# An identity transpose in every empty pause of a recurrence's TensorE stream

## The edit

In each of a step's two pauses TensorE transposes the identity (128x128, f32) into columns 256 to 383 of a PSUM bank, wherever `turned` has no real transpose. Nobody reads those columns: in the first pause they are in the second bank of p, in the second one in the last bank of y, both written beyond the slots that the step uses. The transposes wait for nothing and release nothing. A chunk of 64 steps gets 96 of them, the recurrence 1536.

```diff
+                def occupy(piece):
+
+                    unread = (p_bank[1], y_bank[NG - 1])[piece][:, 2 * P:3 * P]
+                    nc.tensor.transpose(unread, ident[:, :], ident[:, :])
+
                 def step(pair, a, t):
...
                     def turned(piece):
                         for at, k in TOK_AT.items():
                             if t in (at, at + 1):
-                                turn_tokens(pair * 2 + (a + 2), k, 2 * (t - at) + piece)
+                                return turn_tokens(pair * 2 + (a + 2), k, 2 * (t - at) + piece)
                         for e, at in enumerate(ROWS_AT):
                             if t in (at, at + 1):
-                                turn_rows(pair * 2 + a, e, 2 * (t - at) + piece)
+                                return turn_rows(pair * 2 + a, e, 2 * (t - at) + piece)
+                        occupy(piece)
```

## What the kernel has to compute

```python
# x: (8, 1024, 512); adj: (1024, 1024), used as W1; f32
h = jnp.maximum(_layernorm(x), 0.0)
# first part: a recurrence over T = 1024 tokens
def step(memory, token):
    h = jnp.concatenate([token, memory], axis=-1)
    h = jax.nn.gelu(h @ W1.T + b1, approximate=False)
    proposed = h @ W2.T + b2
    g = jax.nn.sigmoid(proposed)
    memory = memory * (1.0 - g) + proposed * g
    return (memory, memory)
x = x + scan(step, zeros, h over time)
# second part: per batch, two causal kernels of similarity, applied to v
h = jnp.maximum(_layernorm(x), 0.0)
x = x + (w_l * K_l + (1 - w_l) * K_g) @ (h W_V^T) @ W_O^T
```

## Where the time went without the edit

| | |
|---|---|
| Time, median of 3 | 6601.44 us |
| The profiled execution's own time | 6602.74 us, span 6601.0 us |
| Mean granted clock of TensorE | 0.689 |
| PE busy | 6139.3 us (93%), 146092 instructions |
| PEld busy (weight loads) | 4962.6 us (75%), 146092 instructions |
| DVE busy | 4856.6 us (74%) |
| ACT busy | 2691.4 us (41%) |
| The step's 131072 short matmuls | 179 to 181 ns each, overlapping |

### Profiler output for the unedited kernel

The page is one execution under the profiler, slowest core; times in us unless marked ns, Lnnn a source line. Parts: engine busy times, 40 slices in busy tenths (PEclk is TensorE's granted clock), DMA queues, the critical chain, the costliest instruction groups (busy, mean ns, idle before and its releaser), DMA issues. The chain is left out here.

```text
span 6601.0 us, 347077 instructions
## 1 busy us (share of the span) xinstructions
PE 6139.3 (93%) x146092; PEld 4962.6 (75%) x146092; DVE 4856.6 (74%) x26672; ACT 2691.4 (41%) x11278; POOL 231.8 (4%) x1036
## 2 busy tenths in 40 slices
PE   5999999999999999999999999999996999999999
PEld 4888888888888888888888888888884555555555
DVE  6777777777877777777778777777774765556667
ACT  1444444444444444444444444444442333333333
POOL 0000000000000000000000000000000000000000
PEclk6656565666656565655556665656566999999999
DMA  2000000000000000000000000000001110100111
GB/s 68 11 17 11 17 20 11 17 11 17 11 20 11 17 11 17 11 20 17 11 17 11 17 14 17 11 17 11 17 14 70 39 33 31 34 33 29 37 39 36
DMA packets 65446, 143.27 MB, mean 22 GB/s; under 512 B 7440, under 2 KB 7440, under 8 KB 63888
## 3 DMA queue, kind: packets, MB, share of 16 engines
q1 hardware_dynamic: 63888, 120.88, 5.9%
HBM read 87.04 MB, written 33.82 MB: 18 GB/s over the span
## 5 line engine op out<-in xcount | busy, mean ns | idle before, releaser
L565 PEld LDWEIGHTS psum<-mem,w1m_hi 128*128 128x128 f16 x32768 | 1816.3, 102 | 418.6 <-DVE mem L404 388.4
L565 PEld LDWEIGHTS psum<-hid,w2t_hi 128*128 128x128 f16 x32768 | 1827.7, 102 | 340.3 <-DVE hid L514 330.2
L565 PE MATMUL psum<-mem,w1m_hi 128*128 128x24 bf16 x32768 | 1926.3, 181 | 166.9 <-DVE mem L404 63.9
L565 PE MATMUL psum<-hid,w2t_hi 128*128 128x24 bf16 x32768 | 1966.9, 181 | 94.0 <-DVE hid L514 30.3
L565 PE MATMUL psum<-hid,w2t_lo 128*128 128x24 bf16 x32768 | 1946.3, 179 | 0.3 <-issue 0.3
L565 PE MATMUL psum<-mem,w1m_lo 128*128 128x24 bf16 x32768 | 1906.3, 179 | 0.0
L565 PEld LDWEIGHTS psum<-hid,w2t_lo 128*128 128x128 f16 x32768 | 1851.2, 103 | 0.4 <-issue 0.4
L565 PEld LDWEIGHTS psum<-mem,w1m_lo 128*128 128x128 f16 x32768 | 1830.4, 103 | 0.0
L344 ACT ACTIVATE hid<-pre_sum 128x16 f32<-128x16 f32 x4096 | 873.6, 216 | 950.4 <-DVE pre_sum L507 949.5
L507 DVE TENSOR_REDUCE pre_sum<-psum 128x16 f32<-128x64 f32 x4096 | 883.4, 223 | 412.1 <-PE psum L565 412.1
L514 DVE TENSOR_TENSOR hid<-hid 128x16 f32<-128x16 f32 x8192 | 995.8, 170 | 27.5 <-issue 8.9
(11 more groups left out here) (212 smaller groups left out, 7083.6 us busy)
## 6 DMA issues: line engine op xcount, KB each, us to landing
xa<-in_x SPq DMA_DIRECT2D x72, 256.0 KB, 4.2
rows_l<-x SPq DMA_DIRECT2D x9, 2048.0 KB, 9.8
xc<-in_x SPq DMA_DIRECT2D x68, 256.0 KB, 3.7
x<-xo SPq DMA_DIRECT2D x65, 256.0 KB, 2.9
xr<-x SPq DMA_DIRECT2D x64, 256.0 KB, 2.8
out<-o SPq DMA_DIRECT2D x64, 256.0 KB, 2.0
adj_sb<-in_adj SPq DMA_DIRECT2D x1, 4096.0 KB, 13.2
adj_m<-in_adj SPq DMA_DIRECT2D x1, 4096.0 KB, 22.2
```

What stands on the lines that cost most here:

```text
L565: last = nc.tensor.matmul(banks[m // per][:, at:at + W], w[i][:, k, m * P:(m + 1) * P], parts[:, k, :, :], start=first and m % per == 0 an ...
```

## Timing with the edit

Run time went down by 0.86%.

The kernel takes 6544.19 us (median, 6539.82 to 6547.95) against 6600.6 us before: a ratio of 0.9914, interval 0.9897 to 0.9931, or 56 us less. The profiled execution took 6539.82 us with a span of 6538.1 us.

The account below looks back on a forecast made before the run. The bound was one loop of dependent work, repeated 1024 times, pausing twice per step for VectorE. Zero direct cost and about 76 us from the higher clock, nothing in the second part, gave 6525 us, range 6503 to 6570.

Parts of the forecast that it names:

- The direct cost of the transposes: In both pauses of a recurrence step: added identity transposes fit before VectorE's pieces arrive and delay nothing, zero us.
- The strongest counter-case: Recurrence: identity transposes leave the clock at 1.2 GHz, each delays the next weight load 0.02 us; 6632 us; slower: chance 0.05.
- how much of the recurrence holds the high clock: Recurrence: filled pauses hold 2.4 GHz, so the remaining four fifths of 1024 steps gain 0.10 us each; about 76 us net.
- only some stretches hold: Recurrence: filled pauses keep the high clock in some stretches only, so 30 to 50 us come back; no separate chance.
- the allowance for steps that VectorE binds: Recurrence steps bound by extra VectorE work: a little, not sized separately, taken off the gain to reach about 76 us.

## Review

### Why the prediction was right, and which term was too large

The time fell by 56 us, from 6600.6 to 6544.19 us, inside the range of 6503 to 6570; 6525, a fall of 76, was named as the likeliest.

**The main cause.** Filling the two pauses that TensorE makes in each step of the recurrence keeps it at 2.4 GHz instead of 1.2 for most of the time, and a step is 0.10 us shorter there. The granted clock over 200 to 4900 us rose from 0.60 to 0.91, that is from 0.20 to 0.82 of the time at the high level, and 0.62 x 1024 steps x 0.10 us is 63 us. Measured by GpSimd's waits, the recurrence gave 55.5 us; 4 of the 8 us between the two are the first steps of the loop's turns, which got longer (below), and the rest is not taken apart. An ordinary step didn't change at a given clock: 4.73 to 4.74 us at the low one, 4.62 to 4.63 at the high one, with and without the added transposes.

**Is it the clock, and not the added instruction?** With a matmul of only 8 columns in place of each added transpose, as many instructions in the same places, the clock stayed at 0.60, the step at 4.73 us and the kernel took 6607.56 us beside 6602.62. With one transpose more in every pause the clock was 0.99 and the kernel took 6533.81 us. With two ordinary f16 matmuls of 128 columns in place of each added transpose it was 0.90 and 6544.76 us. The time follows the clock in all of them.

**The direct cost of the transposes was taken as zero: right for the ordinary step.** The next weight load still waited for VectorE, after 0.15 to 0.20 us of idle time at the low clock and 0.31 to 0.39 us at the high one. The first pause is 0.61 us long with a transpose or without, the second 0.65 us at the low clock and 0.69 us at the high one. TensorE's own work there is not what ends them. Outside this, the first step of each turn of the loop, seven in the recurrence, got longer: 53.7 us in all before, 58.0 after. With one transpose more in every pause it was 59.8 us, but with two f16 matmuls in place of each added transpose 53.8, so that the cause stays open.

**The strongest counter-case was that turning the identity doesn't count for the clock and each transpose costs 0.02 us, with 6632 us: wrong.** No row shows the 0.02 us, and the pauses are as long with a transpose as without. And the transposes count as ordinary matmuls do. The Trainium skill says of PE-mode transposes ("TensorE: Matmul & The Clock Gate", Part 4) that they don't count as busy in the same way and the high clock doesn't engage for them. Here the measurement decides otherwise: with the f32 transposes the share at the high clock was 0.82, with f16 matmuls in their place 0.80.

**The term that was too large is how much of the recurrence holds the high clock.** The prediction let all remaining four fifths of the steps gain, 82 us, and took a little off for steps that VectorE binds. In fact 0.62 of the time changed over, and 0.18 stayed low: about 0.18 x 1024 x 0.10 = 18 us of the 20 that are missing. So its case that only some stretches hold, for which it gave 30 to 50 us, was in part what happened. The pauses show why some could fail to hold. At the high clock the fill (the three matmuls of 128 columns that stand in each pause anyway) and the transpose end sooner while VectorE's result doesn't come sooner, so the idle time before the next weight load is 0.31 us where it was 0.15 in the first pause, and 0.39 us where it was 0.20 in the second; the state that one wants to hold leaves TensorE idle for longer. With one transpose more in every pause the share was 0.98, and 69 us were saved of the 76 forecast. What is left has not been taken apart: the allowance for steps that VectorE binds, and the loop's first steps, which were 6 us longer there than before.

**Filling one pause is worth less than half.** With the first pause alone filled the kernel took 6586.03 us, with the second alone 6591.56 us, beside 6602.62: 17 and 11 us, where both gave 56.

**Why twice the clock gives 2% of a step.** The short matmuls, 64 for y and 64 for p in a step (the prediction says 128 and 128), start one after another at a pace that hardly depends on it. TensorE's weight loads in the kernel after, at the high clock and, behind the dots, at the low one:

```profile
3025.59 0.10 PEld L565 LDWEIGHTS psum<-mem,w1m_hi 128*128 128x128 f16 x1
3025.61 0.10 PEld L565 LDWEIGHTS psum<-mem,w1m_lo 128*128 128x128 f16 x1
3025.64 0.10 PEld L565 LDWEIGHTS psum<-mem,w1m_hi 128*128 128x128 f16 x1
3025.66 0.10 PEld L565 LDWEIGHTS psum<-mem,w1m_lo 128*128 128x128 f16 x1
...
3027.88 0.10 PEld L565 LDWEIGHTS psum<-hid,w2t_lo 128*128 128x128 f16 x1
3027.91 0.10 PEld L565 LDWEIGHTS psum<-hid,w2t_hi 128*128 128x128 f16 x1
3027.93 0.10 PEld L565 LDWEIGHTS psum<-hid,w2t_lo 128*128 128x128 f16 x1
3027.96 0.10 PEld L565 LDWEIGHTS psum<-hid,w2t_hi 128*128 128x128 f16 x1
```

They start about 25 ns apart at the high clock and about 27 ns at the low one, and so do most of the others; with the waits inside the groups the means are 26.5 and 27.7 ns. Over 128 matmuls that is 0.15 us, of which the second pause, longer by 0.04 us at the high clock, takes a part back: 0.11 us are left, and 0.10 was measured. The Trainium skill gives such a floor ("TensorE: Matmul & The Clock Gate", section "Wait — 56ns, not 53.3ns?": start-to-start never falls below about 25 ns, however few the columns), and the trace agrees. What the higher clock saves in the fills and transposes goes into idle time in the pauses.

### What to carry to other kernels

When a chain of short matmuls has small pauses, read the granted clock and not the busy share: TensorE was booked 93% busy before and still spent four fifths of the recurrence at 1.2 GHz. If the pauses are ended by another engine, idle work on the array in all of them can hold the high clock, and here it left the ordinary step as long as it was at either level. Size it for what is left of the pause at the high clock, where the work is shorter and the gap longer, and check that it still fits at the low one; here even two transposes did. Expect little from it where short matmuls are bound by their starting pace: here twice the clock was worth 2% of a step.

### What the runs showed of the hardware

- Two gaps in a step of 4.7 us, in which TensorE's weight loads stood idle for 0.34 and 0.38 us (medians at the low clock, kernel before), went with the low clock for four fifths of the recurrence. With 8-column matmuls in them the clock was 0.60 over the recurrence, with one f32 transpose each 0.91, with two 0.99.
- The effect of filling is more than additive: one pause of two gave 0.70 or 0.68, both 0.91, from 0.60.
- f32 transposes of the identity and f16 matmuls of token values hold the clock alike (0.91 and 0.90).
- Matmuls of 24 columns start 25 ns apart at 2.4 GHz and 27 ns apart at 1.2 GHz.
- Why the clock falls for 0.18 of the time with single transposes, though every pause has one, is shown only as far as more work in the pauses removes most of it. Why one such stretch falls and the next, with the same pauses, doesn't is left open.
